# Contiguous one-hot operands, a root product in pieces, and a TensorE start-up filler in a graph network kernel on one core

**Profiler page.** The page is one execution under the profiler, slowest core; times in us unless marked ns, Lnnn a source line. Parts: engine busy times, 40 slices in busy tenths (PEclk is TensorE's granted clock), DMA queues, the critical chain, the costliest instruction groups (busy, mean ns, idle before and its releaser), DMA issues. The chain is left out here.

```text
span 1912.6 us, 28877 instructions
## 1 busy us (share of the span) xinstructions
PE 1792.1 (94%) x10081; PEld 1594.5 (83%) x10082; DVE 956.0 (50%) x1439; ACT 632.5 (33%) x853; POOL 314.7 (16%) x277
## 2 busy tenths in 40 slices
PE   5999969999999999999958897999999999899988
PEld 2458668777899999898848897999988999899988
DVE  6313559756667766765445556223333333433363
ACT  3200045534555555565422223122112222222220
POOL 0000036353334444444220000000000000000000
PEclk9765789999999999999978998999998999999999
DMA  3210058655879878998533121222112222132111
GB/s 119 93 36 0 19 168 227 187 160 162 231 201 266 233 213 238 267 283 248 152 67 107 58 64 45 55 69 84 39 33 75 75 74 63 34 96 59 38 50 48
DMA packets 96001, 226.47 MB, mean 118 GB/s; under 512 B 10274, under 2 KB 36116, under 8 KB 95940
## 3 DMA queue, kind: packets, MB, share of 16 engines
q1 hardware_dynamic: 72951, 153.22, 25.4%
q0 software_dynamic: 19104, 70.00, 15.8%
q10 hardware_dynamic: 3885, 2.41, 0.4%
HBM read 186.23 MB, written 39.36 MB: 118 GB/s over the span
## 5 line engine op out<-in xcount | busy, mean ns | idle before, releaser
L521 PE MATMUL layers_ps_o<-layers_w_hi,layers_g_hi 128*125 128x384 f32 (+1 forms) x1040 | 360.8, 347 | 4.2 <-DVE layers_w_lo L387 4.2
L522 PE MATMUL layers_ps_o<-layers_w_lo,layers_g_hi 128*125 128x384 f32 (+1 forms) x1040 | 360.4, 347 | 0.0
L523 PE MATMUL layers_ps_o<-layers_w_hi,layers_g_lo 128*125 128x384 f32 (+1 forms) x1040 | 359.9, 346 | 0.0
L1955 PE MATMUL l_means_ps<-l_means_w_hi,l_means_g_hi 128*128 128x512 f32 (+1 forms) x912 | 239.6, 344 | 7.1 <-DVE l_means_g_lo L1813 7.1
L1955 PE MATMUL l_means_ps<-l_means_w_hi,l_means_g_lo 128*128 128x512 f32 (+1 forms) x912 | 236.4, 340 | 0.0
L1955 PE MATMUL l_means_ps<-l_means_w_lo,l_means_g_hi 128*128 128x512 f32 (+1 forms) x912 | 235.4, 340 | 0.0
L1602 ACT CAST l_means_w_hi<-w_raw 128x768 fp32r<-128x768 f32 x204 | 170.3, 838 | 196.3 <-PE l_means_ps L1955 184.8
L1802 DVE TENSOR_TENSOR l_means_w_lo<-w_raw,l_means_w_hi 128x768 fp32r<-128x768 f32 x204 | 187.0, 949 | 75.4 <-ACT l_means_w_hi L1602 57.9
L548 PE MATMUL layers_ps_g<-a,h_hi 125*128 125x316 f32 x840 | 197.1, 317 | 28.4 <-DVE h_lo L158 12.2
L521 PEld LDWEIGHTS layers_ps_o<-layers_w_hi,layers_g_hi 128*125 128x125 f32 x1040 | 193.8, 186 | 11.2 <-issue 5.9
L523 PEld LDWEIGHTS layers_ps_o<-layers_w_hi,layers_g_lo 128*125 128x125 f32 x1040 | 193.7, 186 | 5.3
(11 more groups left out here) (305 smaller groups left out, 2234.5 us busy)
## 6 DMA issues: line engine op xcount, KB each, us to landing
w_raw<-in_L_gnn_W_rel SPq DMA_DIRECT2D x204, 384.0 KB, 7.4
...
```

The costliest lines, as they stand in the source:

```text
L521: t.matmul(out, g_hi[:, f, rows], w_hi[:, f, cols], start=(f == 0), stop=False)
L522: t.matmul(out, g_hi[:, f, rows], w_lo[:, f, cols], start=False, stop=False)
L523: mm = t.matmul(out, g_lo[:, f, rows], w_hi[:, f, cols], start=False, stop=(f == fc - 1))
L1955: mm = t.matmul(ps_y[j][:, o0:o1], g[:, f, at], w[:, f, o0:o1], start=(f == 0 and opens and g is g_hi and w is w_hi), stop=(f == fc - 1 an ...
```

**Old kernel.**

| | us |
|---|---|
| three runs, without a profile | 1918.2, 1918.44, 1913.0 (median 1918.2) |
| the profiled execution | 1914.25 |
| its span | 1912.6 |
| PE busy / DVE busy / ACT busy / POOL busy | 1792.1 / 956.0 / 632.5 / 314.7 |
| `prepare` to its last PE product | 240.4 |

**Computes.**

```
h   = relu(layernorm(x))
agg[r, n] = sum of h[src] over the edges of type r into n;  cnt[r, n] = their number
h1  = sum over r of (agg[r] / max(cnt[r], 1)) @ W_rel[r]  +  h @ W_root + b_rgcn
out = normalized_adjacency(h1 @ W_gcn) + b_gcn
```

**Modification.** One-hot operands get the edge column outermost, so that PE reads 128, 186 or 240 neighbouring elements. To write them, DVE compares with small runs: a value is stored 8 times (6 for tile numbers, 5 for `tile_sums`) and read again for each run of 8 (6, 5) elements; the copies of the iotas on ACT (L890, L891, L1655) go. The operand of `counts` becomes 128 wide. The root product is cut into 60 products (`root(count)`: 4 behind each chunk, 1 behind each group of counts, 10, 6, 8 times 1, 2, and the rest), its bias becomes two float32r products, and its result is stored in 20 transfers instead of 5. The normalization's statistics move ahead of the places, and the transposes ahead of the first chunk. PE multiplies a tile of ones 12 times before it waits for the first keys. The first unit's target list is spread on the chip, and the store of `targets` moves into `add_means`.

```diff
+SLOT_RUN = 8
+TILE_RUN = 6
+KEY_RUN = 5
+WARM = 12
+def by_runs(rows, run):
+    return rows.rearrange("p (a r) -> p a r", r=run)
...
+            sp.dma_start(bias_raw, bias.unsqueeze(0)).then_inc(bias_loaded, 16)
...
-            for d in range(NT - 1):
-                sp.wait_ge(o_taken, 2 * d + 2)
-                sp.dma_start(sums[d * NP:(d + 1) * NP, :], h[:, d, 0:width]).then_inc(root_stored, 16)
-            sp.wait_ge(list_copied, 1)
-            flat = targets.rearrange("u (t s) -> (u t) s", s=SLOT)
-            sp.dma_start(flat[0:SLOT, :], list_rows[:, 0, :]).then_inc(list_stored, 16)
-            sp.dma_start(flat[SLOT:tiles, :], list_rows[0:tiles - SLOT, 1, :]).then_inc(list_stored, 16)
-            sp.wait_ge(o_taken, 2 * NT)
-            sp.dma_start(sums[(NT - 1) * NP:N, :], h[:, NT - 1, 0:width]).then_inc(root_stored, 16)
+            for d in range(NT):
+                for a_half in range(2):
+                    sp.wait_ge(o_taken, 2 * d + a_half + 1)
+                    cols = slice(a_half * half, (a_half + 1) * half)
+                    for at in halves():
+                        sp.dma_start(sums[d * NP + at.start:d * NP + at.stop, cols], h[at, d, cols]).then_inc(root_stored, 16)
...
-            s.copy(slot_iota[:], iota[0:EP, 0:SLOT].unsqueeze(2).broadcast_to([EP, SLOT, chunk])).then_inc(iotas_ready, 1)
-            s.copy(tile_iota[:], iota[0:EP, :].unsqueeze(2).broadcast_to([EP, tiles, chunk])).then_inc(iotas_ready, 1)
+            act.wait_ge(bias_loaded, 16)
+            s.copy(bias_hi[:], bias_raw).then_inc(bias_hi_ready, 1)
+            act.wait_ge(loads_taken, 1)
+            s.copy(loads_by[:], loads[:].unsqueeze(3).broadcast_to([EP, 2, EC, SLOT_RUN])).then_inc(loads_by_ready, 1)
...
-            v.tensor_copy(tile_sums[:], ps_tile[:, :, 0]).then_inc(sums_copied, 1)
-            dve.wait_ge(earlier_ready, 1)
-            dve.wait_ge(sums_copied, 1)
-            v.tensor_tensor(offsets, earlier_keys, tile_sums[:].unsqueeze(1).broadcast_to([EC, EC, types]), ALU.mult)\
-                .then_inc(offsets_ready, 1)
+            v.tensor_copy(tile_sums[:], ps_tile[:, :, 0:1].broadcast_to([EC, types, KEY_RUN])).then_inc(sums_copied, 1)
             dve.wait_ge(totalled, 1)
             then(v.tensor_scalar(lots_i[:], ps_total, 1.0 / lot_slots, 0.5 - 0.5 / lot_slots, ALU.mult, ALU.add))
             v.tensor_scalar(lots[:], lots_i[:], 1.0, None, ALU.max).then_inc(lots_ready, 1)
+            dve.wait_ge(earlier_ready, 1)
+            dve.wait_ge(sums_copied, 1)
+            runs = EC // KEY_RUN
+            v.tensor_tensor(offsets.rearrange("p k (a r) -> p k a r", r=KEY_RUN),
+                            earlier_keys.rearrange("p k (a r) -> p k a r", r=KEY_RUN),
+                            tile_sums[:].unsqueeze(2).broadcast_to([EC, types, runs, KEY_RUN]), ALU.mult)\
+                .then_inc(offsets_ready, 1)
...
+            for k in range(1, NT):
+                ins = statistics(k)
+            then(ins)
+            row_scales(v, then, dve, inverted, rooted, 1, moments, stats, var, rstd, tmp, range(NT))
+            v.scalar_tensor_tensor(shift[:], moments[:, :, 0], -1.0, rstd[:], ALU.mult, ALU.mult).then_inc(scales_ready, 1)
+            dve.wait_ge(bias_hi_ready, 1)
+            v.tensor_tensor(bias_lo[:], bias_raw, bias_hi[:].bitcast(F32), ALU.subtract).then_inc(bias_ready, 1)
...
+            v.engine_nop().then_inc(placed, 1)
...
-            then(v.scalar_tensor_tensor(slot_of[:], tile_i[:], -float(SLOT), pos, ALU.mult, ALU.add))
-            then(v.tensor_copy(tile_of[:], tile_i[:]))
+            then(v.scalar_tensor_tensor(slot_of[:], tile_i[:].unsqueeze(2).broadcast_to([EP, EC, SLOT_RUN]), -float(SLOT),
+                                        pos.unsqueeze(2).broadcast_to([EP, EC, SLOT_RUN]), ALU.mult, ALU.add))
+            then(v.tensor_copy(tile_of[:], tile_i[:].unsqueeze(2).broadcast_to([EP, EC, TILE_RUN])))
...
-                then(v.tensor_tensor(is_slot[:], slot_iota[:], slot_of[:, at].unsqueeze(1).broadcast_to([EP, SLOT, chunk]),
-                                     ALU.is_equal))
-                v.tensor_tensor(is_tile[:, n % 2], tile_iota[:], tile_of[:, at].unsqueeze(1).broadcast_to([EP, tiles, chunk]),
-                                ALU.is_equal)
+                then(v.tensor_tensor(in_runs(is_slot[:], SLOT_RUN),
+                                     by_runs(iota[0:EP, 0:SLOT], SLOT_RUN).unsqueeze(1).broadcast_to(slot_rows),
+                                     slot_of[:, at].unsqueeze(2).broadcast_to(slot_rows), ALU.is_equal))
+                v.tensor_tensor(in_runs(is_tile[:, n % 2], TILE_RUN),
+                                by_runs(iota[0:EP, :], TILE_RUN).unsqueeze(1).broadcast_to(tile_rows),
+                                tile_of[:, at].unsqueeze(2).broadcast_to(tile_rows), ALU.is_equal)
                 for i in range(2):
-                    ins = v.tensor_tensor(at_slot[:, n % 2, i], is_slot[:],
-                                          loads[:, i, at].unsqueeze(1).broadcast_to([EP, SLOT, chunk]), ALU.mult)
+                    ins = v.tensor_tensor(in_runs(at_slot[:, n % 2, i], SLOT_RUN), in_runs(is_slot[:], SLOT_RUN),
+                                          loads_by[:, i, at].unsqueeze(2).broadcast_to(slot_rows), ALU.mult)
...
-            slots_of_chunk(0)
...
-                                node_of[:, n * group:(n + 1) * group].unsqueeze(1).broadcast_to([SLOT, NP, group]),
+                                node_of[:, n * group:(n + 1) * group].unsqueeze(1).broadcast_to([SLOT, SLOT, group]),
...
+            for t in range(UNIT):
+                ins = v.tensor_scalar(first_list[:, t, :], ident16[:], row_list[:, 0, t:t + 1], None, ALU.mult)
+            ins.then_inc(first_ready, 1)
...
+            dve.wait_ge(first_spread, 1)
+            v.tensor_copy(list_now[:], ps_first)
...
+            def root(count):
+                for i in range(done[0], done[0] + count):
+                    n, f = i // fc, i % fc
+                    cols = slice(n % 2 * half, (n % 2 + 1) * half)
+                    out = bank[0:NP, 4 + n % 2, 0:half]
+                    if i == 0:
+                        pe.wait_ge(root_loaded, 16)
+                        pe.wait_ge(bias_ready, 1)
+                        pe.wait_ge(one_row_ready, 1)
+                        pe.wait_ge(root_g_ready, fc)
+                    if f == 0:
+                        if n >= 2:
+                            pe.wait_ge(o_taken, n - 1)
+                        t.matmul(out, one_row[:, 0:NP], bias_hi[:, cols], start=True, stop=False)
+                        t.matmul(out, one_row[:, 0:NP], bias_lo[:, cols], start=False, stop=False)
                     mm = t.matmul(out, root_g[:, f, n // 2 * NP:(n // 2 + 1) * NP], root_w[:, f, cols],
                                   start=False, stop=(f == fc - 1))
-                mm.then_inc(o_summed, 1)
+                    if f == fc - 1:
+                        mm.then_inc(o_summed, 1)
+                done[0] += count
...
-                        mm = t.matmul(ps_slot[:, i, 0:tiles], at_slot[:, n % 2, i, :, c], is_tile[:, n % 2, :, c],
+                        mm = t.matmul(ps_slot[:, i, 0:tiles], at_slot[:, n % 2, i, c, :], is_tile[:, n % 2, c, :],
...
+            pe.wait_ge(consts_ready, 2)
+            for i in range(WARM):
+                t.matmul(bank[:, small_bank, 0:4 * SLOT].rearrange("p (a s) -> p a s", a=4), ones[:],
+                         ones[:].unsqueeze(1).broadcast_to([SLOT, 4, SLOT]), start=True, stop=True, skip_group_check=True)
...
-            slots(0)
+            pe.wait_ge(placed, 1)
             for f in range(fc):
                 turn(f)
-            slots(1)
-            root(0)
-            slots(2)
-            root(1)
-            root(2)
-            slots(3)
-            root(3)
-            slots(4)
-            counts(0)
-            counts(1)
-            root(4)
-            for n in range(2, tiles // group):
+            for n in range(EC // chunk):
+                slots(n)
+                root(4)
+            for n in range(tiles // group):
                 counts(n)
+                root(1)
...
-            root(5)
+            root(10)
...
-                if i == 4:
-                    root(7)
+                root(1 if i < 8 else 0)
             pe.wait_ge(list_ready, 1)
             flat = row_list.rearrange("p u t -> p (u t)")
             t.transpose(ps_list[:, 0, :], flat[:, 0:SLOT], ident[:])
             t.transpose(ps_list[0:tiles - SLOT, 1, :], flat[:, SLOT:tiles], ident[:]).then_inc(list_turned, 1)
-            root(8)
-            root(9)
+            pe.wait_ge(first_ready, 1)
+            t.matmul(ps_first, ones[:], first_list[:].rearrange("p t s -> p (t s)"), start=True, stop=True)\
+                .then_inc(first_spread, 1)
+            root(2)
+            root(10 * fc - done[0])
...
+            flat = targets.rearrange("u (t s) -> (u t) s", s=SLOT)
```

(16 more changed lines are left out.)

175 lines of the change are left out of this document (92 added, 83 removed).

**Forecast.**

`prepare` was taken as a chain through PE, slowed by stepped moving operands. Stage terms summed to -132 us, from the profiled 1914.25 to 1782; allowing for the runs' median, 1784 was forecast (1765 to 1802; with rivals 1 and 2, 1760 to 1820).

**After the run.**

| | before | after |
|---|---|---|
| median of the runs, us | 1915.6 (4 runs, 1911.8 to 1918.4) | 1775.9 (4 runs, 1774.7 to 1777.4) |
| profiled execution: span, us | 1912.6 | 1772.9 |

A forecast was written before the change was run, and what follows sets the result against it.

The forecast's parts named there:

- Columns: Columns groups beside units 4 to 8 of the main loop: 1.9 us each, together -37 us (-25 to -40).
- signs of being wrong: Slot pairs over 200 ns, DVE's `is_slot` over 2 us, or a granted clock of 0.5 between 45 and 70 us.
- the chunks: Start of `prepare` up to the last slot product: first chunk ready at 38.7, end at 69.5 against 127.5 us, -58.
- node counts: Stage of `prepare` behind the chunks, 52.8 us before: -31.4 us (-29.5 to -33), each root piece taken at 1.0.
- inversion: Stage of `prepare` behind the ranks, 29.0 us before: -0.5 us (+3 to -3).
- DVE-bound -62: Chunks with DVE as the only bound: end at 65.6 us, 4 us below the forecast for them.
- first unit: Wait ahead of the first unit's products: the list is already there, -3.2 us (0 to -4).
- ranks: Stage of `prepare` up to the inversion, 17.1 us before: +2.4 us (-2 to +5).
- tail: Last stage of `prepare`, 14.0 us before: -1.3 us (+2 to -5), smaller stores of the root product hidden behind it.
- (1): Rival, 12%: PE stays at the lower clock level in `prepare`; chunks +19, later stages +11, 1814 us.
- (2, 4): Rivals: DVE falls to one element a cycle on short runs (8%, 1816 us); DVE pays at each run's start (2%, 1964).
- (3): Rival, 4%: the operands' step isn't what costs; pairs keep 343 and 445 ns, chunks -18 instead of -58, 1866 us.

**Why the prediction was right, and where its terms were off.**

**The main steps held.** The moving operand's step was what cost: slot pairs took 81 ns from start to start ((47.18 - 44.43) / 34), forecast 87. The node pair became 60 ns, by its width alone (+27.4 us when undone). The Trainium skill's figure of 81 ns for a sustained pair of 128 columns (TensorE: Matmul & The Clock Gate, "Back-to-back issue gap") was met with 186 columns and undercut with 5, so it is no floor here. Columns: -41.0 with the rest, forecast -39.9; DVE 5.6 us a chunk ((12.4 + 9.0 + 6.4) / 5), forecast 5.9. None of the signs of being wrong appeared: slot pairs were far below 200 ns, `is_slot` took 1.29 us, and the granted clock was 1.00 from 45 us to the end of the chunks.

**The total is closer than its terms.** 1784 was 8 us too high. The two terms that were forecast too cheap (node counts and inversion, 5.5 us) hide part of the 13 us by which the others together were too dear; so far the nearness is luck. Three terms lie outside the ranges or bounds given for them: the chunks just beyond the DVE-bound -62, the node counts (-29.5 to -33) and the first unit (0 to -4).

A small slip is in the reading of prices: they were taken from durations, which hold the end of the last product. From starts the columns product with its step costs 412 ns and not 445, which the saving per group (5.3 us instead of 5.6) shows.

**Chunks, -58, measured -62.6.** Two steps were too dear. The first chunk was ready 1.9 us earlier than forecast (36.8 against 38.7); the filler explains 1.1 of it, which the prediction took at nothing. And the first round cost 7.6 us instead of 9.8, since the clock rose inside the first slot group (4.45 us, then root pieces of 0.69).

**Node counts and inversion, -31.4 and -0.5, measured -28.6 and +2.2.** The failed step is the root piece "0.69 to 1.38, I take 1.0". It costs 1.42 between short products. In the stages of these groups the granted clock stood at 0.62 and 0.58 although PE had hardly a gap, and the pieces between them didn't lift it. Among the ranks it fell with PE busy all the time:

```profile
110.20:111.20 1.00, 1.00 (x18) 0.97 (x17) 1.00 (x1) 0.00 (x0) 0.00 (x0) 1.00 0.03 8
111.20:112.20 1.00, 1.00 (x18) 1.00 (x17) 0.13 (x1) 0.00 (x0) 0.00 (x0) 0.78 0.00 0
112.20:113.50 1.30, 1.30 (x4) 0.51 (x4) 1.25 (x1) 0.00 (x0) 0.00 (x0) 0.50 0.00 0
```

Thirteen pieces stand in the two stages, twelve at 1.42 and one at 0.74: 4.8 us over the 1.0 that was taken. A bias product at the lower clock in the node counts (0.92 us instead of 0.4) makes most of the rest of the 5.5 us that are missing. Moving 14 pieces away brought the first unit forward by 9.9 us.

**First unit, -3.2, measured -6.2.** The prediction let the smaller stores "hide behind" the tail and counted the list alone. The new way of storing also shortens the wait that closes the block, by 3.3 us. With whole stores PE's gap is 12.3 us against 15.2 before, so the rest of the change, the list above all, gave 2.9, near the 3.2 that were forecast for it.

**Tail and ranks**, -3.9 and +0.8 against -1.3 and +2.4, lie in the ranges given for them.

The rivals: PE was at 0.94 in the chunks, not at the lower level (1), though it was in most of two later stages; DVE kept its rate (2, 4); the step was the cause (3).
